# q and k as rows of the contraction in DRAM, outer rows of q fetched ahead of the rest, and new orders

### Which function is being tuned?

```python
x = x + L0_attn(layernorm(x))          # long convolution with gates
x = x + L0_xattn(layernorm(x), ctx)    # below
x = x + L0_ffn(layernorm(x))           # low-rank feed forward
x = x + L1_attn(layernorm(x))          # self attention, one head
x = x + L1_xattn(layernorm(x), ctx)    # linear attention
x = x + L1_ffn(layernorm(x))           # feed forward with fp4 weights and inputs

def L0_xattn(q, k):                    # HD = 8, NH = 16
    Q, K, V = (split_heads(...) for q @ w_q.T + b_q, k @ w_k.T + b_k, k @ w_v.T + b_v)
    scores = einsum('bhqd,bhkd->bhqk', Q, K) / sqrt(HD)
    scores = where(mask == 0, -1e9, scores)
    out = softmax(scores) @ V
    return out @ w_o.T + b_o
```

### What does the change do?

The three DRAM tensors get a row for each row of the contraction: s_q holds 96 rows of 4 KB for each group, s_k 96 rows of 8 KB for each half of the sequences, s_n 4 rows of 4 KB for each group. A store writes one term to all rows that take it, from half of the partitions each, and is counted for each term. Queries are fetched in three transfers of 32 partitions: two once the high and middle terms are stored, the last once the low term is. Keys are fetched in two transfers of 48 partitions for each half, shifts in one. The features of q and k are permuted on the host. The rows of ones come from the host in place of the kernel's own tile. The steps of all engines stand in a new order. The diff is cut; "..." stands for what is left out.

```diff
-        queries.0@0 gates.3@6 values.0@2 values.1@0 turn1.1@7 turn1.2@3 pen_turn@4 queries.1@7 queries.2@3
-        kv_rows.0@7 kv_rows.1@6 kv_rows.2@5 finals.3@4 kv_rows.3@3 peaks.000@4 peaks.001@0 values.2@2
-        peaks.002@1 peaks.003@7 peaks.010@0 kv_sums.0@4 peaks.011@1 values.3@7 turn1.3@6 peaks.012@0 peaks.013@1
-        peaks.100@6 queries.3@0 kv_sums.1@4 peaks.101@2 peaks.102@1 peaks.103@6 turn_shifts.0@3 peaks.110@5
-        peaks.111@4 peaks.112@3 peaks.113@7 peaks.200@6 peaks.201@5 peaks.202@1 peaks.203@4 peaks.210@3
...
+        finals.1@2 finals.2@6 values.0@2 pen_turn@3 values.1@5 gates.3@6 values.2@4 finals.3@6 turn1.1@1
+        kv_rows.0@6 queries.1@1 turn1.2@3 kv_rows.1@0 peaks.000@1 peaks.001@7 peaks.002@3 peaks.003@2
+        peaks.010@7 peaks.011@4 peaks.012@3 peaks.013@2 queries.2@5 values.3@7 turn1.3@4 turn_shifts.0@4
+        kv_sums.0@2 queries.3@5 kv_rows.2@4 kv_rows.3@5 kv_sums.1@2 scores.000@4 scores.001@0 scores.002@5
+        scores.003@2 scores.010@7 scores.011@4 peaks.100@0 peaks.101@3 peaks.102@5 peaks.103@6 scores.012@0
...
+        turn_weight.4@3 turn_weight.5@5 turn_weight.6@2 turn_weight.7@6 turn5.0@1 turn_weight.8@5 gate_up.00@56
...
-        masks.3 shift0.0 shift0.1 masks.4 head_ones shift0.2 moments0.3 split_biases.0 split_biases.1 products.0
-        shift0.3 y_cos.0 products.1 any_copy y_cos.1 products.2 y_cos.2 products.3 gating.0 split_biases.2
-        add0.0 split_biases.3 stats1.0 moments1.0 gating.1 y_cos.3 gating.2 add0.1 shift1.0 stats1.1 moments1.1
-        add0.2 stats1.2 moments1.2 shift1.1 split_biases.4 query_bias.0 shift1.2 table_step.00 table_step.01
...
+        products.2 products.3 gating.0 add0.0 stats1.0 moments1.0 y_cos.2 y_cos.3 split_biases.0 shift1.0
+        gating.1 split_biases.1 split_biases.2 split_biases.3 split_biases.4 any_copy query_bias.0 gating.2
...
+        lin_query.2 x_steps.0 apply4.3 sums_copy.3 xT4.3 lin_query.3 apply4b.1 place_weight.0 place_weight.1
+        apply4b.2 place_weight.2 place_weight.3 place_weight.4 place_weight.5 place_weight.6 place_weight.7
...
+        load_rows load_early load_late store_keys.00 store_keys.01 store_keys.02 load_ones place_keys.0
+        store_queries.00 store_queries.01 place_parts store_queries.02 load_gu_low place_queries.00
+        place_queries.01 load_gu_high store_queries.10 store_queries.11 store_keys.10 store_keys.11
+        store_keys.12 store_shifts.0 store_queries.12 place_shifts.0 place_queries.10 place_queries.11
...
-    q_dram = nc.dram_tensor("s_q", [P, TERMS, B * L], BF16).ap()
-    k_dram = nc.dram_tensor("s_k", [P, TERMS, B * P], BF16).ap()
-    n_dram = nc.dram_tensor("s_n", [B, 2, 2, PAIRS, L], BF16).ap()
+    q_dram = nc.dram_tensor("s_q", [G, PR, PAIRS * W], BF16).ap()
+    k_dram = nc.dram_tensor("s_k", [2, PR, PAIRS * H2], BF16).ap()
+    n_dram = nc.dram_tensor("s_n", [G, 4, PAIRS * W], BF16).ap()
...
-    k6 = sb("k6", [P, G, PAIRS, 2, W], BF16)
+    k6 = sb("k6", [P, 2, 2, PAIRS, H2], BF16)
     q6 = sb("q6", [P, G, PAIRS, W], BF16)
...
-    nmb = sb("nmb", [P, G, GB, 2, 2, PAIRS], BF16)
+    nmb = sb("nmb", [P, G, 2, 2, PAIRS, GB], BF16)
...
-                                     q6[0:PR, g, pair, b * L:(b + 1) * L], k6[0:PR, g, pair, :, b * P:b * P + LC],
+                                     q6[0:PR, g, pair, b * L:(b + 1) * L],
+                                     k6[0:PR, g // KB, :, pair, (g % KB) * W + b * P:(g % KB) * W + b * P + LC],
...
-                    last = pe.matmul(out[:, at:at + P], k6[0:NR, g, h // 2, h % 2, b * P:(b + 1) * P],
+                    keys_at = (g % KB) * W + b * P
+                    last = pe.matmul(out[:, at:at + P], k6[0:NR, g // KB, h % 2, h // 2, keys_at:keys_at + P],
...
-                    act.wait_ge(q_stored[g % 2], 48 * (g // 2))
+                    for n, stored in enumerate(q_stored):
+                        act.wait_ge(stored, (32, 32, 16)[n] * (g - 1))
...
-            def place_ones():
-                act.wait_ge(ones_ready, 1)
-                act.dma_start(k6[PR:NR].rearrange("p g s j w -> p (g s) (j w)"),
-                             heads_ones[:].rearrange("p j w -> p (j w)").unsqueeze(1).broadcast_to(
-                                 [4, G * PAIRS, 2 * W])).then_inc(ones_placed, 16)
...
+                pool.wait_ge(scored, U * GB * KB * (g // KB + 1))
...
+            def load_ones():
+                sp.dma_start(k6[PR:NR].rearrange("p i j s w -> p i (j s w)").bitcast(F32),
+                             A["heads"].unsqueeze(1).broadcast_to([4, 2, PAIRS * H2])).then_inc(ones_placed, 16)
+
...
             def store_keys(i, n):
-
                 sp.wait_ge(*((k_high, i + 1), act_own.done("k_mid", i), (k_low, i + 1))[n])
-                if n == 0 and i > 0:
-                    sp.wait_ge(k_stored, 48 * i)
-                at, m = (0, 3, 5)[n], 3 - n
-                sp.dma_start(k_dram[:, at:at + m, i * H2:(i + 1) * H2],
-                             k3[:, i, n].unsqueeze(1).broadcast_to([P, m, H2])).then_inc(k_stored, 16)
+                if i > 0:
+                    sp.wait_ge(k_stored[n], (16, 32, 32)[n] * i)
+                if n == 0:
+                    sp.dma_start(k_dram[i, 5 * HD:7 * HD].rearrange("r (s w) -> (r s) w", w=H2),
+                                 k3[:, i, 0]).then_inc(k_stored[0], 16)
+                    return
+                for j in range(2):
+                    at, m = ((3, 0)[n - 1], (7, 9)[n - 1])[j] * HD, n + 1
+                    sp.dma_start(k_dram[i, at:at + m * HD].rearrange("(t d) (s w) -> (d s) t w", t=m, w=H2),
+                                 k3[j * P // 2:(j + 1) * P // 2, i, 0:m]).then_inc(k_stored[n], 16)
             def place_keys(i):
-
-                if i == 0:
-                    sp.wait_ge(k_zeroed, 4)
-                    sp.wait_ge(k_copied, 4)
-                sp.wait_ge(k_stored, 48 * (i + 1))
-                for g in range(i * KB, (i + 1) * KB):
-                    for j in range(2):
-                        src = bass.AP(k_dram.tensor, k_dram.offset + j * HD * TERMS * B * P + g * W,
-                                      [[B * P, HD * TERMS], [2 * HD * TERMS * B * P, PAIRS], [1, W]])
-                        sp.dma_start(k6[j * PR // 2:(j + 1) * PR // 2, g, :, j, :], src).then_inc(k_placed, 16)
+                sp.wait_ge((k_zeroed, k_copied)[i], 4)
+                for n in range(3):
+                    sp.wait_ge(k_stored[n], (16, 32, 32)[n] * (i + 1))
+                if i > 0:
+                    sp.wait_ge(k_placed, 32 * i)
+                for j in range(2):
+                    mine = slice(j * PR // 2, (j + 1) * PR // 2)
+                    sp.dma_start(k6[mine, i, j].rearrange("r s w -> r (s w)"), k_dram[i, mine]).then_inc(k_placed, 16)
             def store_queries(g, n):
-
                 sp.wait_ge(*((q_high, g + 1), act_own.done("q_mid", g), pool_own.done("q_low", g))[n])
+                if g > 0:
+                    sp.wait_ge(q_stored[n], (32, 32, 16)[n] * g)
+                if n == 2:
+                    sp.dma_start(q_dram[g, 5 * HD:7 * HD].rearrange("r (s w) -> (r s) w", w=W),
+                                 q3[:, g % 2, 2]).then_inc(q_stored[2], 16)
+                    return
+                for j in range(2):
+                    at, m = ((0, 3)[n], (9, 7)[n])[j] * HD, 3 - n
+                    half = q3[j * P // 2:(j + 1) * P // 2, g % 2, n]
+                    sp.dma_start(q_dram[g, at:at + m * HD].rearrange("(t d) (s w) -> (d s) t w", t=m, w=W),
+                                 half.unsqueeze(1).broadcast_to([P // 2, m, W])).then_inc(q_stored[n], 16)
+
+            def place_queries(g, n):
+                if n == 0:
+                    sp.wait_ge(q_stored[0], 32 * (g + 1))
+                sp.wait_ge(q_stored[1], 32 * (g + 1))
+                if n == 1:
+                    sp.wait_ge(q_stored[2], 16 * (g + 1))
                 if n == 0 and g >= 2:
-                    sp.wait_ge(q_stored[g % 2], 48 * (g // 2))
-                at, m = (5, 3, 0)[n], n + 1
-                sp.dma_start(q_dram[:, at:at + m, g * W:(g + 1) * W], q3[:, g % 2, 0:m]).then_inc(q_stored[g % 2], 16)
-
-            def place_queries(g):
-                sp.wait_ge(q_stored[g % 2], 48 * (g // 2 + 1))
-                if g >= 2:
-                    sp.wait_ge(q_placed[g % 2], 16 * (g // 2))
-                src = bass.AP(q_dram.tensor, q_dram.offset + g * W,
-                              [[B * L, PR], [PR * B * L, PAIRS], [1, W]])
-                sp.dma_start(q6[0:PR, g], src).then_inc(q_placed[g % 2], 16)
+                    sp.wait_ge(q_placed[g % 2], 48 * (g // 2))
+                for at in ((0, 8 * HD), (4 * HD,))[n]:
+                    mine = slice(at, at + 4 * HD)
+                    sp.dma_start(q6[mine, g].rearrange("r s w -> r (s w)"), q_dram[g, mine]).then_inc(q_placed[g % 2], 16)
...
-                sp.dma_start(n_dram[g * GB:(g + 1) * GB].rearrange("b t j s q -> (b t j s) q"),
```

(78 more changed lines are left out.)

180 lines of the change are left out of this document (71 added, 109 removed).

### What did one profiled run look like?

How to read it: one execution, slowest core, us unless ns; L and a number is a source line. 1 busy time by engine, 2 the same in 40 slices (tenths; PEclk the granted TensorE clock), 3 DMA queues, 4 the chain that set the end, 5 groups by cost and what they waited for, 6 DMA issues and landing times.

```text
span 173.2 us, 3356 instructions; the slowest of 8 cores (166.3 to 173.2 us)
## 1 busy us (share of the span) xinstructions
PE 138.1 (80%) x1078; PEld 98.0 (57%) x1078; DVE 124.3 (72%) x406; ACT 121.4 (70%) x309; POOL 80.1 (46%) x125
## 2 busy tenths in 40 slices
PE   0098998894929999999999979698886467984973
PEld 0037887662717666777687643586764243553763
DVE  0763999742935997986562863686899978899780
ACT  8737576886433274488999799988976397868551
POOL 8234796999200300013011163404365768899900
PEclk9999999999996999999999999999999969999699
DMA  3898328068589150000000000000000000000011
GB/s 119 150 277 325 87 74 170 13 199 237 147 187 146 35 149 16 4 9 6 6 0 4 2 0 4 0 0 0 6 0 0 0 0 0 0 2 2 30 34 62
DMA packets 14584, 10.83 MB, mean 63 GB/s; under 512 B 1605, under 2 KB 13670, under 8 KB 14566
## 3 DMA queue, kind: packets, MB, share of 16 engines
q1 hardware_dynamic: 14434, 10.48, 23.7%
q10 hardware_dynamic: 132, 0.13, 0.6%
HBM read 6.74 MB, written 3.74 MB: 60 GB/s over the span
## 4 chain that ended last, share of the span: by engine, by line
PE 46%; DVE 17%; ACT 17%; DMA 8%; issue 7%; POOL 2%; SPq 1%; DVEq 0%; POOLq 0%
PE bank L664 5%; PE bank L645 4%; PE bank L649 4%; PE bank L522 4%; DMA all_keys<-in_all_keys 3%; DVE nm L1001 3%; DMA q<-s_q 3%; ACT xn L280 3%; DVE wide L975 3%; PE bank L622 3%; PE bank L846 3%; PE bank L626 2%; PE bank L594 2%; PE bank L505 2%; PE bank L826 2%
## 5 line engine op out<-in xcount | busy, mean ns | idle before, releaser
L270 POOL TENSOR_TENSOR n_rs<-n_mv,neg_half 128x2 f32<-128x2 f32 x28 | 20.0, 719 | 57.6 <-DVE n_mv L265 56.3
L1001 DVE TENSOR_REDUCE nm<-bank 128x4 f32<-128x480 f32 x32 | 19.3, 650 | 8.6 <-PE bank L626 8.6
L280 ACT ACTIVATE xn<-x,n_nb,n_rs 128x128 f32<-128x128 f32 x40 | 17.5, 492 | 7.3 <-DVE n_nb L274 7.3
L1302 ACT ACTIVATE probs<-bank 120x512 f32<-120x512 f32 x32 | 16.7, 614 | 6.5 <-PE bank L649 6.2
L622 PE MATMUL bank<-pen,identb 128*128 128x480 bf16 x32 | 12.3, 383 | 5.9 <-issue 3.2
L826 PE MATMUL bank<-guT,xT 128*128 128x352 f32 x32 | 12.3, 527 | 4.8 <-ACT dnT L1370 3.3
L957 DVE TENSOR_TENSOR x<-bank,x 128x256 f32<-128x256 f32 x12 | 5.0, 420 | 12.6 <-PE bank L690 7.0
L257 DVE BATCH_NORM_STATS2 n_st<-x 128x6 f32<-128x128 f32 x48 | 11.4, 279 | 2.8 <-DMA x<-in_x 2.5
L649 PE MATMUL bank<-q,k 100*128 100x128 bf16 x128 | 12.4, 218 | 0.0
L626 PE MATMUL bank<-k,q 96*128 96x240 bf16 x64 | 12.3, 274 | 0.0
L645 PE MATMUL bank<-penT,identb 128*128 128x512 bf16 x32 | 12.2, 381 | 0.1
(11 more groups left out here) (235 smaller groups left out, 410.5 us busy)
## 6 DMA issues: line engine op xcount, KB each, us to landing
k<-s_k SPq DMA_DIRECT2D x8, 192.0 KB, 6.5
q<-s_q SPq DMA_DIRECT2D x4, 384.0 KB, 6.1
all_late<-in_all_late SPq DMA_DIRECT2D x1, 883.0 KB, 10.1
s_k<-k SPq DMA_DIRECT2D x2, 384.0 KB, 5.0
s_q<-q SPq DMA_DIRECT2D x4, 192.0 KB, 3.2
x<-in_x SPq DMA_DIRECT2D x4, 128.0 KB, 4.5
s_k<-k SPq DMA_DIRECT2D x2, 256.0 KB, 4.9
s_q<-q SPq DMA_DIRECT2D x4, 128.0 KB, 2.9
```

What stands on the lines that cost most here:

```text
L270: pool.tensor_tensor(self.rs[:, g, :], self.mv[:, g, :, 1], self.half[:], ALU.pow).then_inc(self.rstd_ready, 1)
L280: last = act.activation(out[:, b, :], x[:, b, :], ACT.Identity, bias=self.nb[:, g, b:b + 1], scale=self.rs[:, g, b:b + 1])
L1001: dve.tensor_reduce(nm[:, g, b, :, 2 * i:2 * i + 2].rearrange("p j s -> p s j"), banks.of["peak", u][:, 0:4 * LC].rearrange("p (s j k) -> ...
L1302: act.activation(probs[:, j % 2, 4 * i:4 * i + 4, :].rearrange("p h q -> p (h q)"), banks.of["score", u][0:LC, :], ACT.Exp, scale=float(HD ...
```

### How long did it take before?

| | before |
|---|---|
| time, median of 3 runs | 175.06 us (174.29 to 175.57) |
| time of the profiled execution | 174.95 us |
| its span on the slowest core (core 4) | 173.2 us |
| spans of all cores | 166.3 to 173.2 us |
| TensorE (PE) busy | 138.1 us, 80% |
| VectorE (DVE) busy | 124.3 us, 72% |
| ScalarE (ACT) busy | 121.4 us, 70% |
| GpSimd (POOL) busy | 80.1 us, 46% |
| DMA packets | 14584, of which 13670 under 2 KB |
| HBM read, written | 6.74 MB, 3.74 MB |

### What was predicted before the run?

It took TensorE as the bound up to 104 us, with time lost ahead of 61 us. Savings of 2.6 + 3.2 + 1.7 + 1.9 = 9.4 us, about 5 kept, gave 170.0 us, range 166.0 to 174.5.

### Did it help?

The edit cost 3.2% of the run time.

| | before | changed |
|---|---|---|
| time, median of 6 runs | 174.68 us | 180.45 us (179.29 to 181.11) |
| ratio of changed to before | | 1.032 (95% interval 1.026 to 1.038) |
| span of the profiled execution | 173.2 us (core 4) | 178.4 us (core 5) |
| mean span of the 8 cores | 169.9 us | 175.5 us |
| DMA packets | 14584 | 8806 |

The change is slower by 5.8 us. The same bytes travel in fewer packets.

The account below looks back on a forecast made before the run.

Parts of the forecast that it names:

- the sum: Whole forecast: 2.6 us first wait, 3.2 second wait, 1.7 clock and 1.9 bias splits make 9.4 us; about 5 kept.
- The fetch itself is faster: Exchange of q: store and fetch of the last third take 4 us together, not 7.8, covering the first wait.
- The waits for q of group 0 and group 1 go: TensorE's waits of 2.57 us for group 0 and 3.25 us for group 1 go, with the 1.7 us clock fall.
- Nothing set against the new orders ahead of the last layer: PE, ScalarE and VectorE work downstream taken as the same; only moved weight turns booked, up to 2 us before the last layer.
- The issues: Sync queue: some ten transfers more issued between 33 and 63 us, one reason to keep about 5 us.
- strongest way to the other side: Issues of 0.5 us make fetches of groups 1 to 3 late, weight copies delay the last layer: 177.5 us; chance 0.12.
- The bias splits behind the first residual: Chain before the first queries: bias splits of 1.26 and 0.67 us move after the residual of group 0, saving 1.9 us.
- Downstream is the same: PE, ScalarE and VectorE work downstream unchanged; moved weight turns may cost up to 2 us before the last layer.

### Why was the prediction wrong?

The prediction said 170.0 us, 5 us faster. Measured were 180.45 us against 174.68, ratio 1.032 (1.026 to 1.038). The main cause is the new orders of the steps. The kernel before with the new orders and its old transfers took 181.8 us (ratio 1.042, 1.027 to 1.057), and in its trace it stands at 172.8 us at the last residual, as the changed kernel does, against 167.2 before. The changed kernel with three places of the orders put back, which are the order of the first loads, the place of the second key fetch and the last layer, took 175.4 us (ratio 1.010, 1.001 to 1.019). The new transfers are no gain either: in the old orders they made the kernel 2.4% slower (1.3 to 3.4).

The step that failed is the sum. It booked the waits of TensorE for q as time saved and put nothing against them for the new orders, except up to 2 us before the last layer. It kept only 5 of 9.4 us, but for weight copies and some ten more transfers, not for new waits between the engines. TensorE did wait 1.4 us less for q and k of the four groups (2.9 us in place of 4.3, mean of the cores). But up to the last GELU its other waits grew by 4.0 us, and 1.8 us more were lost inside the last layer. Step by step:

- **The fetch itself is faster: right, but mis-sized.** The prediction took 4 us from the last store of q to its landing, without a working, where the kernel before needed 7.8. Measured on the slowest core are 5.5 us (34.98 to 40.46). The diff names two fetches for a group, and the prediction said that the first goes out while the low term is made. In the trace it is issued at 36.0 us, after the last store at 34.98: both fetches stand behind all stores in the queue's order. From the first issue to the last landing the fetch of group 0 took 4.2 us in place of 4.8 (mean of the cores), and 4.3 with the old 512 B pieces cut into three transfers: the rows of 4 KB themselves brought next to nothing.
- **The waits for q of group 0 and group 1 go: half right.** In the mean of the cores they fell from 2.0 and 1.6 us to 1.1 and 0. The prediction read both from one core, where they were 2.6 and 3.2 us. For group 2 the wait grew, from 0.7 to 1.8 us in the mean and to 3.27 on the slowest core, with the clock at 0.81 of full behind it. One queue issues everything in order: the fetch of the second half of the keys stood behind five stores whose terms were not all ready until 51.9 us (slowest core), went out at 54.8 us in place of 44.8 (mean), and its 768 KB were in flight beside q of group 2. Put ahead of those stores it halved the wait to 0.8 us; then the stores landed late beside it. Making the first two groups' fetches earlier still, in the old orders, only moved the wait on: 7.6 us for group 2 and 179.3 us in all.
- **Nothing set against the new orders ahead of the last layer: the step that failed first.** By the last GELU the changed kernel is 3.0 us behind, 2.6 of them idle time of TensorE. It waits 1.2 us more for the maxima that it turns for the scores, 0.6 us more within the scores, 0.7 us more ahead of the first products of q and k, and 1.1 us more for its first weights, since the keys' weights are now loaded behind the mask. With the new orders and the old transfers it waits in the same places, 2.3 us more than before at the maxima and scores together, and only 0.1 us for group 2. So the wait for group 2 is one part, not the cause of the whole.
- **The issues: named, and a part of the transfers' own cost.** The prediction's strongest way to the other side was about 0.5 us per issue on one queue, with 177.5 us and a chance of 0.12. The issues of q took 17.1 us of the queue in place of 7.5, all issues 37.1 in place of 33.9. In the old orders that counts: the kernel before with its transfers cut into more issues was 2.9% slower (1.7 to 4.1), and with the new transfers instead 2.4% slower. The cut kernel had more issues than the new transfers and also fewer partitions in each, so how much of the 2.4% is issue time stays open. In the new orders it doesn't show: with the old transfers, and 31.8 us of issues, they were as slow.
- **The bias splits behind the first residual: right, in part.** On the slowest cores the high term of the first queries is copied at 30.17 us in place of 32.10. In the mean it is 31.2 in place of 31.3, with a start that is 1.1 us later: some 1.2 of the 1.9 us, taken back by the later start. The prediction missed that start: TensorE waits 9.7 us for the keys' weights in place of 8.6 (mean of the cores). The five kernels with the new load order waited 8.9 to 9.7 us, the six with the old one 8.1 to 8.6.
- **Downstream is the same: wrong in the last layer.** The prediction allowed up to 2 us before the last layer for the weight copies. That stretch did not grow (11.86 and 11.85 us). The loss came inside the layer: from first to last SiLU 14.0 us in place of 12.2. All kernels here with the new order of that stretch took 14.0 to 14.2, all with the old one 12.2 to 12.9. TensorE waits between gate products for steps that now come later on the other engines, as these lines of the changed kernel (core 5) show, where it waited 0.4 to 0.6 us before:

```profile
153.13 2.60 PE L832 MATMUL bank<-guT,xT 128*128 128x352 f32 x8 [1.51 <-ACT xT L1221]
157.00 0.41 PE L509 MATMUL bank<-all_first,k 128*128 128x128 f32 x2 [1.26 <-POOL k L348]
```

The Trainium skill ("Trainium Kernel Development and Optimization", Key Constraints) says that DMAs issued from the Sync, Scalar and GpSimd queues run on the same 16 DMA engines and interleave, and that issuing from several of them only saves the sequencer's issue time. The traces agree on the sharing within one queue: beside the 768 KB of keys a fetch of q took 7.47 us in place of 2.8, and with the keys issued earlier the slowest store of group 2 took 6.1 us in place of 3.6. No run here moved a transfer of q or k to another engine's queue.

What stays open: the last 1.0% above the kernel before (0.1 to 1.9) was not taken apart. In the trace of the kernel with the three places put back it is 0.6 us at the last GELU, 1.2 us more by the last linear query and 0.6 us more within the last layer. How the load order, the key fetch and the last layer share the two thirds is not shown. The runs of single places have overlapping intervals or none, and the stages of the traces carry a spread of their own: the changed kernel and three kernels that differ from it only later reached the first peaks at 40.7, 39.9, 39.2 and 39.1 us.

### What carries over to other kernels?

When a change brings a new order of everything, the order needs terms of its own in the sum, and it is swapped separately from the mechanism: here each half was slower alone, by 2.4 and 4.2%, and both together by 3.2%. A wait taken away on the path is only saved if no other takes its place: for each engine's new list of steps, ask what it now waits for. Where one queue issues every transfer, follow it in its order and ask of each transfer what stands behind it, who needs that, and what large transfer will be in flight beside it; look one and two groups further. And add up its issue times: 16 more issues of q came to 9.6 us there. Take a wait from all cores: on the slowest one the two waits were 2.6 and 3.2 us, in the mean 2.0 and 1.6.

### What did the runs show of the hardware?

- A smaller transfer landed sooner, but not in proportion, and the length of its rows in DRAM hardly counted. 384 KB of q in 512 B pieces landed in 4.9 us in the median of all cores. A third of it, on 32 partitions, landed in 3.1 us in 512 B pieces and in 3.0 us in rows of 4 KB, both in the old orders (2.8 us in the changed kernel). Small stores of 64 KB took 2.1 us. The Trainium skill ("DMA: Bandwidth & Descriptors", Anatomy of one DMA) gives, for a DMA issued from GpSimd, about 2 us of cost that does not scale with its size, most of it until the last byte is confirmed. The 2.1 us, for stores from the sync queue, lie near it. That such a cost is why a third of the bytes doesn't land in a third of the time is an inference here.
- An issue's own time depends on its shape: 0.59 us for a store from 64 partitions that writes several rows for each, 0.52 us for one of 128 partitions, 0.36 us for a fetch of 32 rows. Cutting the old stores of q in two by partitions raised an issue from 0.47 to 0.60 us in the median, and cutting the fetch in three from 0.32 to 0.45 us: a piece took longer to issue than the whole.
- After an idle stretch of 7.84 us TensorE ran at the lower of its two clocks (granted 0.50), a pair of products in 0.80 us in place of 0.41, and while it was busy without a break it went back to 0.41 us. The Trainium skill ("TensorE: Matmul & The Clock Gate", What's actually happening) says that the throttled state is the default and that activity releases it; the trace agrees, the pair being back at 0.41 us by 65.75 us.
